# Two transformer blocks on eight cores: the end of layer 0's attention in another order, with one copy moved from ScalarE to VectorE

## The chip, the cores and the metric

The kernel runs as one program on all 8 NeuronCores of a Trainium2 chip. Each core computes 128 of the 1024 token rows of the output; no core talks to another. The time of a run is that of its slowest core, in device microseconds.

## What is computed

Two blocks one after the other, on x of shape (2, 512, 144) with a condition vector of 144 values for each of the 2 sequences:

```
mod = silu(c) @ ada_w + ada_b                       # shift, scale, gate for both halves
h = layer_norm(x, ln1) * (1 + scale) + shift
x = x + gate * (softmax(q k^T / 3) v) @ wo          # 16 heads of 9, over 512 tokens
h = layer_norm(x, ln2) * (1 + scale) + shift
x = x + gate * (gelu(h @ fc1) @ fc2)                # layer 0: 144 -> 576 -> 144
x = x + gate * sum_e cw_e * (gelu(h @ w1_e) @ w2_e) # layer 1: 4 experts, the best 2 of them
```

Layer 1 has the same attention with its own weights, and the mixture of experts in place of the single MLP.

## The kernel before, in words

A core holds its own tile of 128 tokens and the three others of its sequence, because layer 1's attention needs all 512 of them after layer 0. So layer 0 is computed for four query tiles (T = 4), layer 1 for one. Everything stays in the core's memories; no tile scheduler is used. Every engine has its own program, written in the order in which it runs, and the engines wait for one another by named semaphores. An engine's queue is strictly in order: what waits there holds up all that is written behind it.

**Layer 0's attention** is cut into 32 units, each a pair of heads of one query tile (8 units to a tile), and into 16 groups of two units. For a unit, TensorE first computes scores for the row maximum (`for_max`), VectorE takes the negative maximum (`mx`, L661), GpSimd writes it in bf16 parts into the queries (`max_parts`), TensorE transposes these queries again (`less_queries`, L1030, one group at a time, two transposes), VectorE copies them out (`qmT`, L666), TensorE computes the scores less the maximum (`less_max`, L994, 8 matmuls), ScalarE takes the exponential (`prob`, L459), and TensorE multiplies with the values (`group_outputs`, L1048, 16 matmuls to half a group). `less_max` runs LAG = 4 units behind `for_max`. The loop over i on TensorE interleaves all of this by i.

When a query tile w is through: ScalarE copies its outputs (`oS`), TensorE transposes them to tokens (`outputs_to_tokens`, L1060), VectorE divides by the sums (`outputs`: `rc` L674 and `o_tok` L676), TensorE transposes the heads (`tokens_to_heads`, L1067 and L1068, semaphore `heads_tr`), the result is copied to `oT` (`heads_out` on ScalarE, semaphore `oT_ev`), and TensorE projects (`project_heads`, L1079 and L1082). Tile 3, the last, has its own functions (`last_tokens_to_heads`, L1074 and L1075, and VectorE's `last_outputs`, whose copy is L740).

**Layer 0's MLP** comes in two halves of two tiles. Its first half starts under the end of the attention: VectorE normalises tiles 0 and 1 (`z`, `normalise` L593 for the 128 main features, `normalise_parts` L607 for the 16 others in six copies), TensorE transposes them (`transpose_z`, L841 and L848), VectorE computes the modulation (`columns(1)`: four operations L640 over `ada_m` and `ada_r`; `modulation(1)`: `ab_a`, `ab_p`, `ab_b`, L647 to L650), and applies it to the small part (`modulated_parts` L617 and L618, `tail_parts` L626 to L630), ScalarE applies it to the large one (`hT`, L407, `modulate(1, 0)`), and TensorE runs the up projection (L1149, L1151). On GpSimd the splitting of weights into parts (`split_weights`: TENSOR_SCALAR L269, TENSOR_TENSOR L271, each twice for a piece) runs beside all this from 72.9 to 79.2 us.

PSUM has 8 banks of 512 words. `other_bank` gives the bank of a group's query transposes, `PROJ_BANK`, `pv_bank` and others those of other work, and two users of a bank are kept apart by waits: in `less_queries` the group with g % 4 == 3 waits for `on`, that is for VectorE's `outputs` of the tile before.

The order of VectorE's queue behind its 32 maxima:

```
normalise(1, 0)
normalise_parts(1, 0)
outputs(0, 2, 3, pv_bank(0, 2 * NHG))
less_out(0, NGRP[0] - 1)
columns(1)
```

Of the kernel before, what the change touches and what calls it, by code (L numbers as in the profile page):

```python
# [11 lines left out]
P = 128  # L12
# [48 lines left out]
LAG, SLOTS = 4, 3  # L61
NU = (T * NPAIR, NPAIR)
NGRP = (T * NHG, NHG)
PROBS = 3
GD = (NHG - 1) * GW
# [6 lines left out]
KEYS1_BANK = ((0, 3), (1, 6))  # L72
V0_BANK = (4, 5)
GATE_BANK, GATE_COL = (6, 6, 1, 1), (0, D, 0, D)
LAST_BANK = 1
PROJ_BANK = ((6, 7, 6, 6), (7,))
UP_BANK = (4, 5, 0)
DOWN_BANK = (2, 3, 1, 7)
# [21 lines left out]

def other_bank(l, i):

    w = (i - LAG - 3) // NPAIR
    return 7 if w < 0 or l else 7 - w % 2


def two_blocks(nc, x, consts, ada_main, ada_tail, ada_gates, wqkv, w_tails, w_parts, wo, wo_tails, w1, w2, b2, out):
    ctx = ExitStack()
    with ctx:
# [21 lines left out]
        oT = sb("oT", [GD, 2, S])  # L131
# [51 lines left out]
        ps = ctx.enter_context(nc.psum_tensor("ps", [P, 8, 512], fp32))  # L183
# [7 lines left out]
        s = {n: sem(n) for n in NAMES}  # L191
        AT = "spv spp q_tr q_ev k_tr k0_ev k_ev mx_mm mx nm qm_tr qm_ev st ex pv os_ev ot on".split()
        a = [{n: sem(f"{n}{l}") for n in AT} for l in range(2)]
# [199 lines left out]
        def _(act):  # L393
# [106 lines left out]
            for k in range(NU[0]):  # L500
                exponential(0, k)
                if k == 1:
                    queries_out(0, 1, 0, NPAIR, 7, 2)
                if k == 5:
                    queries_out(0, 2, 0, 4, 7, 3)
                if k == 7:
                    queries_out(0, 2, 4, 8, 7, 4)
                if k in (9, 17, 25):
                    outputs_out(0, k // NPAIR - 1)
                if k == 13:  # L510
                    queries_out(0, 3, 0, 4, 6, 5, SU)
                if k in (13, 21, 29):
                    heads_out(k // NPAIR - 1)
                if k == 15:
                    act.wait_ge(s["x_new"], 1)
                    queries_out(0, 3, 4, 8, 6, 6, SU)
# [46 lines left out]
        def _(v):  # L563
# [40 lines left out]
            def normalise_parts(n, u):  # L604

                for t in tiles_of(n, u):
                    v.tensor_scalar(z[:, t, P:P + RP].rearrange("p (n d) -> p n d", n=NPART)[:, :, 0:DT],  # L607
                                    X[:, t, P:D].unsqueeze(1).broadcast_to([P, NPART, DT]), mv[:, t, 0:1], rstd[:, t:t + 1],
                                    ALU.subtract, ALU.mult).then_inc(ln[n]["zr"], 1)
# [22 lines left out]
            def columns(n):  # L632

                v.wait_ge(s["ada1_in" if n else "ada0_in"], 32)
                v.wait_ge(s["cols_0"], 1)
                for k in range(2):
                    r = TAIL_ROWS[n] if k else P
                    for m in range(2):
                        col = (ada_r if k else ada_m)[0:r, n, m, :]
                        v.scalar_tensor_tensor(col, col, 1.0, silu_row[0:r, :], ALU.mult, ALU.mult,  # L640
                                               accum_out=cols[0:r, n, k, m:m + 1]).then_inc(s["cols_v"], 1)
# [21 lines left out]
            def less_out(l, g):  # L663
                q = a[l]
                v.wait_ge(q["qm_tr"], g + 1)
                v.tensor_copy(qmT[:, g % 2, :, :].rearrange("p n s -> p (n s)"), psb[other_bank(l, 2 * g + 3)][:, 0:2 * P]).then_inc(q["qm_ev"], 1)  # L666
# [53 lines left out]
                if i == 28:  # L720
                    variance_eps(1, 0)
            normalise(1, 0)
            normalise_parts(1, 0)
            outputs(0, 2, 3, pv_bank(0, 2 * NHG))
            less_out(0, NGRP[0] - 1)
            columns(1)
            modulation(1)
            modulated_parts(1, 0)
# [98 lines left out]
        def _(pe):  # L827
# [7 lines left out]
            def transpose_z(n, u):  # L835
                ts = tiles_of(n, u)
                if n == 0:
                    pe.wait_ge(s["consts_in"], 16)
                for k, t in enumerate(ts):
                    pe.wait_ge(ln[n]["z"], TU * u + k + 1)  # L840
                    last = pe.transpose(ps[:, Z_BANK[n][u], k * P:(k + 1) * P], z[:, t, 0:P], idf[:, :])  # L841
                    if n not in PART_NORMS:
                        last = pe.transpose(ps[0:2 * RG, ZT_BANK[n][u], k * P:(k + 1) * P], z[:, t, P - k * RG:P - k * RG + 2 * RG], idf[:, :])
                last.then_inc(ln[n]["zt"], 1)
                if n in PART_NORMS:
                    for k, t in enumerate(ts):
                        pe.wait_ge(ln[n]["zr"], TU * u + k + 1)
                        last = pe.transpose(ps[0:RP, ZT_BANK[n][u], k * P:(k + 1) * P], z[:, t, P:P + RP], idf[:, :])  # L848
                    last.then_inc(ln[n]["ztr"], 1)
# [148 lines left out]
            def less_queries(l, g):  # L998
                q = a[l]
                j, m = divmod(g, NHG)  # L1000
                pe.wait_ge(q["nm"], 2 * g + 2)
                if l == 0:
                    if g == 0:
                        pe.wait_ge(q["k_ev"], 2)
                    elif g == 1 or j == 3 and m == 3:
                        pe.wait_ge(q["qm_ev"], g)
                    if g == 2:
                        pe.wait_ge(q["q_ev"], 2)
                    if g in (4, 5):
                        pe.wait_ge(q["q_ev"], g - 1)  # L1010
                    if g >= 6:
                        w = (g - 6) // NHG
                        if g % NHG == 2:
                            pe.wait_ge(q["os_ev"], w + 1)
                        elif g % NHG == 3:
                            pe.wait_ge(q["on"], 2 * (w + 1))
                        elif g % NHG == 0:
                            pe.wait_ge(s["oT_ev"], w + 1)
                            if w == 0:
                                pe.wait_ge(q["q_ev"], 5)  # L1020
                        else:
                            pe.wait_ge(s["x_new"], w + 1)
                            if w == 0:
                                pe.wait_ge(q["q_ev"], 6)
                elif g == 0:
                    pe.wait_ge(q["q_ev"], 2)
                else:
                    pe.wait_ge(q["qm_ev"], g)
                for pp in range(2):
                    last = pe.transpose(psb[other_bank(l, 2 * g + 3)][:, pp * P:(pp + 1) * P],  # L1030
                                        qk[:, 0, j, 4 * m + 2 * pp:4 * m + 2 * pp + 2, :], idb[:, :])
                last.then_inc(q["qm_tr"], 1)
# [63 lines left out]
            keep_warm(3, 3)  # L1096
            keys(0)
            values(1)
            for i in range(NU[0] + LAG):
                if i < NU[0]:  # L1100
                    for_max(0, i, 1 if 1 <= i <= LAG + 2 else 0)
                if i == 0:
                    keys(1)
                if i == 1:
                    gate_row(0)
                if i == 2:
                    keys(2)
                if i == 3:
                    gate_row(1)
                if i == 4:  # L1110
                    keys(3)
                if i == 6:
                    pe.wait_ge(a[0]["spp"], NSPLIT_K * (NHG - 1) + NSPLIT_Q)
                    pe.wait_ge(a[0]["qm_ev"], 2)
                    queries(0, 1, 0, NPAIR, 7)
                if i == 10:
                    pe.wait_ge(a[0]["spp"], NSPLIT_K * (NHG - 1) + 2 * NSPLIT_Q)
                    pe.wait_ge(a[0]["qm_ev"], 4)
                    queries(0, 2, 0, 4, 7)
                if i == 12:  # L1120
                    pe.wait_ge(a[0]["qm_ev"], 5)
                    queries(0, 2, 4, 8, 7)
                if i >= LAG + 3:
                    group_outputs(0, *divmod(i - LAG - 3, 2))
                if i in (16, 24, 32):
                    outputs_to_tokens(0, i // NPAIR - 2)
                if i in (18, 26, 34):
                    tokens_to_heads(i // NPAIR - 2)
                if i == 18:
                    pe.wait_ge(a[0]["spp"], NSPLIT_K * (NHG - 1) + 3 * NSPLIT_Q)  # L1130
                    queries(0, 3, 0, 4, 6, SU)
                if i == 20:
                    pe.wait_ge(a[0]["qm_ev"], 9)
                    queries(0, 3, 4, 8, 6, SU)
                if i in (20, 28):
                    project_heads(i // NPAIR - 2)
                if i >= LAG:
                    less_max(0, i - LAG)
                if i % 2 and 0 <= (i - 3) // 2 < NGRP[0]:
                    less_queries(0, (i - 3) // 2)  # L1140
                if i == NU[0] + 2:
                    pe.wait_ge(a[0]["ex"], NU[0] - LAG)
                    transpose_z(1, 0)

            def up_part(u, m, main):
                r = P if m < NM0 - 1 else R0
# [218 lines left out]
```

## Time and profile before

| what | us |
|---|---|
| median of 3 runs (lowest, highest) | 148.74 (148.35, 149.56) |
| the profiled execution, its own time | 149.97 |
| span of its slowest core, core 4, which the profile shows (granted clock 0.977) | 148.2 |
| spans of the other seven cores (granted clock 0.997 to 1.000) | 145.7 to 146.5 |
| busy on core 4: TensorE, VectorE, ScalarE, GpSimd | 127.9, 102.6, 77.4, 71.4 |

The span is from the first to the last instruction of a core; some 1.8 us of the time lie around it. The engines' busy times overlap, so a share of the span says little by itself; what counts is which engine's work ends last at a given place. The end of layer 0's attention lies at 70 to 84 us of the span.

### The profile page before, as it was taken

The numbers are of one execution on the slowest core, as the hardware profiler recorded it, in microseconds if no ns is written. First come the engines' busy times: TensorE is split into PE (matmuls) and PEld (weight loads), VectorE is DVE, ScalarE is ACT, GpSimd is POOL, SyncE is SP. The second block draws the span as 40 slices with busy tenths as digits, with TensorE's granted clock in tenths as the row PEclk, the third lists the DMA queues.
The fourth block names the chain that finished last, engine by engine and source line by source line (L and its number), as shares of the span: only waits on it lengthen the run. The fifth ranks groups of instructions, "written<-read, shape, count | busy, mean of one in ns | idle before, by whom it ended". The sixth has DMA issues, their size and how long they took to land.

```text
span 148.2 us, 4554 instructions; the slowest of 8 cores (145.7 to 148.2 us)
## 1 busy us (share of the span) xinstructions
PE 127.9 (86%) x1541; PEld 78.8 (53%) x1547; DVE 102.6 (69%) x248; ACT 77.4 (52%) x116; POOL 71.4 (48%) x160
## 2 busy tenths in 40 slices
PE   5879988789999888888999999897987797688993
PEld 1245645445555554445567486744742355337982
DVE  0573878688899777878978288458439959535651
ACT  4513563778895766566777411821571578501510
POOL 7412676778877777776473022110501249910200
PEclk9999999999999999999999999996589999999999
DMA  3867999439800000000000000000000000000000
GB/s 77 181 198 202 242 226 186 125 111 98 322 7 4 4 0 7 0 2 4 0 4 4 0 0 0 9 0 0 0 0 0 4 0 4 0 0 0 7 0 20
DMA packets 5592, 7.59 MB, mean 51 GB/s; under 512 B 349, under 2 KB 4608, under 8 KB 5341
## 3 DMA queue, kind: packets, MB, share of 16 engines
q1 hardware_dynamic: 5427, 7.16, 20.6%
q8 instruction: 13, 0.21, 0.6%
q10 hardware_dynamic: 144, 0.15, 0.3%
q14 instruction: 8, 0.07, 0.2%
HBM read 7.24 MB, written 0.07 MB: 49 GB/s over the span
## 4 chain that ended last, share of the span: by engine, by line
PE 40%; POOL 21%; DVE 15%; issue 14%; ACT 3%; DMA 3%; POOLq 1%; DVEq 1%; ACTq 0%
POOL wR L269 5%; PE ps L1048 4%; DVE mx L661 4%; PE ps L1281 4%; POOL wR L271 4%; POOL w_rest L271 4%; PE ps L1169 3%; PE ps L1251 3%; PE ps L994 3%; DMA X<-in_x 3%; PE ps L976 2%; PE ps L858 2%; PE ps L1149 2%; PE ps L833 2%; PE ps L934 2%
## 5 line engine op out<-in xcount | busy, mean ns | idle before, releaser
L661 DVE TENSOR_REDUCE mx<-ps 128x2 f32<-128x1024 f32 x40 | 48.0, 1222 | 6.7 <-PE ps L976 6.1
L459 ACT ACTIVATE prob<-ps 128x1024 f32<-128x1024 f32 x40 | 40.3, 1024 | 11.1 <-PE ps L994 10.1
L1048 PE MATMUL ps<-prob,vS 128*32 128x128 f32 x640 | 25.4, 278 | 0.7 <-ACT prob L459 0.7
L833 PE MATMUL ps<-warm 128*128 128x512 bf16 x58 | 18.6, 430 | 3.4 <-DVE warm L683 1.6
L1048 PEld LDWEIGHTS ps<-prob,vS 128*32 128x32 f32 x640 | 15.2, 109 | 8.4 <-issue 7.0
L994 PE MATMUL ps<-qmT,kT 56*128 56x128 bf16 x320 | 16.5, 218 | 1.6 <-DVE qmT L666 0.8
L976 PE MATMUL ps<-kT,qT 54*128 54x512 bf16 x80 | 15.8, 383 | 1.6 <-ACT prob L459 1.1
L262 POOL TENSOR_TENSOR rstd<-ve,minus_half 128x2 f32<-128x2 f32 (+1 forms) x7 | 4.9, 697 | 20.4 <-DVE ve L578 20.4
L994 PEld LDWEIGHTS ps<-qmT,kT 56*128 56x128 bf16 x320 | 9.7, 94 | 8.8 <-issue 8.3
L286 POOL CAST qk<-mx 128x4 bf16<-128x4 f32 x20 | 4.0, 200 | 16.7 <-DVE mx L661 14.8
L833 PEld LDWEIGHTS ps<-warm 128*128 128x128 bf16 x64 | 6.1, 106 | 9.9 <-issue 7.4
L269 POOL TENSOR_SCALAR wR<-w_rest,cst 102x288 bf16<-102x288 f32 (+1 forms) x20 | 10.3, 516 | 1.9 <-POOL w_rest L271 1.7
L212 POOL CAST qk<-qk 128x432 bf16<-128x432 f32 (+2 forms) x8 | 4.0, 505 | 12.0 <-ACT qk L401 11.8
L301 POOL TENSOR_TENSOR w<-w,gates 128x288 f32<-128x288 f32 (+1 forms) x12 | 9.1, 789 | 0.0
L1030 PE MATMUL ps<-idb,qk 128*128 128x128 bf16 x40 | 5.6, 221 | 3.6 <-POOL qk L288 3.4
L401 ACT ACTIVATE qT<-ps 128x512 bf16<-128x512 bf16 (+1 forms) x8 | 5.6, 703 | 5.6 <-PE ps L907 3.2
L666 DVE COPY qmT<-ps 128x256 bf16<-128x256 bf16 x19 | 5.4, 285 | 4.4 <-PE ps L1030 4.4
L401 ACT ACTIVATE kT<-ps 128x1024 bf16<-128x1024 bf16 (+1 forms) x7 | 6.8, 967 | 3.3 <-PE ps L927 3.0
L407 ACT ACTIVATE hT<-ps,ab_b,ab_a 128x256 f32<-128x256 f32 (+1 forms) x7 | 3.7, 547 | 9.0 <-PE ps L841 5.2
L271 POOL TENSOR_TENSOR wR<-w_rest,wR 102x288 bf16<-102x288 f32 (+1 forms) x10 | 7.4, 744 | 1.5
L271 POOL TENSOR_TENSOR w_rest<-w_rest,wR 102x288 f32<-102x288 f32 (+1 forms) x10 | 7.3, 734 | 1.5
L976 PEld LDWEIGHTS ps<-kT,qT 54*128 54x128 bf16 x80 | 4.2, 93 | 7.0 <-issue 5.9
(148 smaller groups left out, 221.2 us busy)
## 6 DMA issues: line engine op xcount, KB each, us to landing
w<-in_w SPq DMA_DIRECT2D x1, 1296.0 KB, 20.9
w_m<-in_w SPq DMA_DIRECT2D x1, 1152.0 KB, 9.4
w_rest<-in_w_parts SPq DMA_DIRECT2D x1, 919.6 KB
ada_m<-in_ada_main SPq DMA_DIRECT2D x1, 435.0 KB
wq_m<-in_wqkv SPq DMA_DIRECT2D x2, 216.0 KB, 7.0
ada_r<-in_ada_tail SPq DMA_DIRECT2D x1, 346.6 KB
X<-in_x SPq DMA_DIRECT2D x2, 144.0 KB, 3.9
ada_g<-in_ada_gates SPq DMA_DIRECT2D x1, 288.0 KB
```

What stands on the lines that cost most here:

```text
L269: pool.tensor_scalar(part, rest, less[0:RP, 2 + n:3 + n], 1.0, ALU.mult, ALU.mult).then_inc(s["w_split"], 1)
L271: pool.tensor_tensor(part if n else rest, rest, part, ALU.subtract).then_inc(s["w_split"], 1)
L301: pool.tensor_tensor(to, to, by, ALU.mult).then_inc(s["gated"], 1)
L401: act.activation(out_, in_, ACT.Copy).then_inc(sem_, 1)
L459: act.activation(prob[:, g % PROBS, 2 * pp:2 * pp + 2, :, :], ps[:, b:b + 2, :].rearrange("p b (c q) -> p b c q", c=T), ACT.Exp, scale=1.0 ...
L661: v.reduce_max(mx[:, j % 2, 2 * n:2 * n + 2], ps[:, b:b + 2, :], AX.X, negate=True).then_inc(q["mx"], 1)
L833: mm(ps[:, bank, :], warm[:, 0:P], warm[:, :], start=True, stop=True)
L976: last = mm(ps[:, b + hh, :], qT[rows, j % 2, n, :], kT[rows, n, :], start=True, stop=True)
L994: last = mm(ps[:, b + hh, c * P:(c + 1) * P], kT[rows, k % NPAIR, c * P:(c + 1) * P], qmT[rows, g % 2, pp, :], start=True, stop=True)
L1030: last = pe.transpose(psb[other_bank(l, 2 * g + 3)][:, pp * P:(pp + 1) * P], qk[:, 0, j, 4 * m + 2 * pp:4 * m + 2 * pp + 2, :], idb[:, :])
L1048: last = mm(ps[RG * h:RG * (h + 1), bank, x * P:(x + 1) * P], vS[:, c, x, h, y * RG:(y + 1) * RG], prob[:, g % PROBS, h, c, :], start=(y = ...
L1281: last = mm(to, hm1[r0:r1, m * P:(m + 1) * P], w2_1[r0:r1, m, :], start=(lo == e * HID), stop=(lo + r1 - r0 == hi))
```

## The change

It rewrites the last four steps of TensorE's loop for layer 0 by hand, from the step that follows the last `for_max`. The scores of unit 29 and those of unit 31 come ahead of the work that stood before them: unit 29 ahead of half a group's outputs, unit 31 ahead of the head transposes of tile 2 and the z transposes. The last group's query transposes go to bank 5 instead of bank 6 and wait for the exponential of unit 27 instead of VectorE's `outputs`. The wait for that exponential ahead of the z transposes is dropped. The copy of tile 2's heads to `oT` goes from ScalarE, where it stood between the exponentials of units 29 and 30, to VectorE, where it stands behind `normalise_parts` and ahead of `columns(1)`; `normalise_parts` itself goes behind the last `less_out`. The work computed is the same.

```diff
-LAST_BANK = 1
+LAST_BANK, LAST_LESS_BANK = 1, 5
@@ other_bank
+    if l == 0 and i == NU[0] + 1:
+        return LAST_LESS_BANK
@@ scalar
-                if k in (13, 21, 29):
+                if k in (13, 21):
                     heads_out(k // NPAIR - 1)
@@ vector
             normalise(1, 0)
-            normalise_parts(1, 0)
             outputs(0, 2, 3, pv_bank(0, 2 * NHG))
             less_out(0, NGRP[0] - 1)
+            normalise_parts(1, 0)
+            v.wait_ge(s["heads_tr"], 3)
+            v.tensor_copy(oT[:, :, 2 * P:3 * P], ps[0:GD, PROJ_BANK[0][2], 0:2 * P].rearrange("p (k s) -> p k s", k=2)).then_inc(s["oT_ev"], 1)
             columns(1)
@@ less_queries
+                        elif g == NGRP[0] - 1:
+                            pe.wait_ge(q["ex"], NU[0] - LAG)
@@ tensor
-            for i in range(NU[0] + LAG):
-                if i < NU[0]:
-                    for_max(0, i, 1 if 1 <= i <= LAG + 2 else 0)
+            for i in range(NU[0]):
+                for_max(0, i, 1 if 1 <= i <= LAG + 2 else 0)
...
-                if i == NU[0] + 2:
-                    pe.wait_ge(a[0]["ex"], NU[0] - LAG)
-                    transpose_z(1, 0)
+            group_outputs(0, NGRP[0] - 4, 1)
+            outputs_to_tokens(0, 2)
+            less_max(0, NU[0] - 4)
+            less_max(0, NU[0] - 3)
+            group_outputs(0, NGRP[0] - 3, 0)
+            less_queries(0, NGRP[0] - 1)
+            group_outputs(0, NGRP[0] - 3, 1)
+            less_max(0, NU[0] - 2)
+            less_max(0, NU[0] - 1)
+            tokens_to_heads(2)
+            transpose_z(1, 0)
+            group_outputs(0, NGRP[0] - 2, 0)
```

How the instructions stand. TensorE before, from the oS transposes of tile 2 (`oS`) to the scores of unit 31: `qmT,kT` are scores less the maximum (8 rows to a unit, here units 28 to 31), `idb,qk` the last query transposes, `prob,vS` outputs, `cst,o_tok` head transposes, `cst,z` z transposes.

```order
L1060 MATMUL ps<-cst,oS 128x128 x2
L994 MATMUL ps<-qmT,kT 128x128 x8
L1048 MATMUL ps<-prob,vS 32x128 x8
L994 MATMUL ps<-qmT,kT 128x128 x8
L1030 MATMUL ps<-idb,qk 128x128 x2
L1048 MATMUL ps<-prob,vS 32x128 x8
L1067 MATMUL ps<-cst,o_tok 108x128
L1068 MATMUL ps<-cst,o_tok 37x128
L994 MATMUL ps<-qmT,kT 128x128 x8
L841 MATMUL ps<-cst,z 128x128 x2
L848 MATMUL ps<-cst,z 102x128 x2
L1048 MATMUL ps<-prob,vS 32x128 x8
```

TensorE now, from the same transposes:

```order
L1066 MATMUL ps<-cst,oS 128x128 x2
L998 MATMUL ps<-qmT,kT 128x128 x16
L1054 MATMUL ps<-prob,vS 32x128 x8
L1036 MATMUL ps<-idb,qk 128x128 x2
L1054 MATMUL ps<-prob,vS 32x128 x8
L998 MATMUL ps<-qmT,kT 128x128 x16
L1073 MATMUL ps<-cst,o_tok 108x128
L1074 MATMUL ps<-cst,o_tok 37x128
L845 MATMUL ps<-cst,z 128x128 x2
L852 MATMUL ps<-cst,z 102x128 x2
L1054 MATMUL ps<-prob,vS 32x128 x16
```

The scores come in pairs of units now, and the head transposes stand behind all four units, where they stood ahead of the last two. The scores of a unit k from 30 on wait for the exponential of unit k - 2.

VectorE before, from the last of the two normalisations of the main features to the first column product of the modulation:

```order
L593 TENSOR_SCALAR z<-X,mv,rstd 128x128
L607 TENSOR_SCALAR z<-X,mv,rstd 128x6x16 x2
L674 RECIPROCAL rc<-ps 128x16 [waits ot0]
L676 TENSOR_TENSOR o_tok<-ps,rc 128x144 [waits on0]
L666 COPY qmT<-ps 128x256 [waits qm_tr0]
L640 SCALAR_TENSOR_TENSOR ada_m,cols<-ada_m,silu_row 128x145 [waits ada1_in,cols_0]
```

VectorE now, over the same stretch:

```order
L595 TENSOR_SCALAR z<-X,mv,rstd 128x128
L676 RECIPROCAL rc<-ps 128x16 [waits ot0]
L678 TENSOR_TENSOR o_tok<-ps,rc 128x144 [waits on0]
L668 COPY qmT<-ps 128x256 [waits qm_tr0]
L609 TENSOR_SCALAR z<-X,mv,rstd 128x6x16 x2
L729 COPY oT<-ps 108x2x128 [waits heads_tr]
L642 SCALAR_TENSOR_TENSOR ada_m,cols<-ada_m,silu_row 128x145 [waits ada1_in,cols_0]
```

The copy of the heads, with its wait for TensorE's head transposes, now stands ahead of the modulation's columns.

## Rows read from the trace of the kernel before

**Rows 1.** The page, the chain that ended last: share of the span by engine.

```profile
PE 40%; POOL 21%; DVE 15%; issue 14%; ACT 3%; DMA 3%; POOLq 1%; DVEq 1%; ACTq 0%
```

**Rows 2.** The chain of waits in order of time: start, us, engine, tile, line.

```profile
74.24 0.29 PE ps L1030 x2
...
74.83 0.59 DVE ada_m L640 x4
...
82.26 0.29 PE ps L1074
```

**Rows 3.** VectorE's timeline: start, us, instruction, idle before and its releaser.

```profile
72.77 0.76 DVE L607 TENSOR_SCALAR z<-X,mv,rstd 128x96 f32<-128x96 f32 x2
...
74.62 0.29 DVE L666 COPY qmT<-ps 128x256 bf16<-128x256 bf16 x1 [0.53 <-PE ps L1030]
74.83 0.35 DVE L640 SCALAR_TENSOR_TENSOR ada_m<-ada_m,silu_row 128x145 f32<-128x145 f32 x1
...
75.34 0.83 DVE L640 SCALAR_TENSOR_TENSOR ada_r<-ada_r,silu_row 102x145 f32<-102x145 f32 x1
...
76.95 0.72 DVE L650 TENSOR_TENSOR ab_b<-ab_p,cols 128x2 f32<-128x2 f32 x1
77.85 0.54 DVE L617 TENSOR_SCALAR hR_parts<-ps,ab_a,ab_b 102x256 bf16<-102x256 f32 x1 [0.18 <-DVE ab_b L650]
...
81.69 0.31 DVE L676 TENSOR_TENSOR o_tok<-ps,rc 128x144 f32<-128x144 f32 x1
82.77 0.42 DVE L740 COPY oT<-ps 108x256 f32<-108x256 f32 x1 [0.77 <-PE ps L1075]
```

**Rows 4.** TensorE's timeline, 72 to 102 us.

```profile
72.83 0.40 PE L994 MATMUL ps<-qmT,kT 56*128 56x128 bf16 x8
73.15 0.65 PE L1048 MATMUL ps<-prob,vS 128*32 128x128 f32 x16
73.73 0.40 PE L994 MATMUL ps<-qmT,kT 56*128 56x128 bf16 x8
...
75.17 0.29 PE L1067 MATMUL ps<-cst,o_tok 128*108 128x128 f32 x1
75.30 0.27 PE L1068 MATMUL ps<-cst,o_tok 128*37 128x128 f32 x1
75.50 0.40 PE L994 MATMUL ps<-qmT,kT 56*128 56x128 bf16 x8
...
82.26 0.29 PE L1074 MATMUL ps<-cst,o_tok 128*108 128x128 f32 x1 [0.26 <-DVE o_tok L676]
...
101.09 2.02 PE L858 MATMUL ps<-wq_m,hT 128*128 128x288 f32 x4 [0.81 <-ACT hT L407]
```

**Rows 5.** ScalarE's timeline, 73 to 79 us.

```profile
73.32 1.94 ACT L459 ACTIVATE prob<-ps 128x1024 f32<-128x1024 f32 x2 [0.55 <-PE ps L994]
75.67 0.38 ACT L401 ACTIVATE oT<-ps 108x256 f32<-108x256 f32 x1 [0.40 <-PE ps L1068]
...
78.41 0.56 ACT L407 ACTIVATE hT<-ps,ab_b,ab_a 128x256 f32<-128x256 f32 x1
```

**Rows 6.** VectorE's timeline: the two kinds of operation without a neighbour on GpSimd.

```profile
86.98 0.30 DVE L640 SCALAR_TENSOR_TENSOR ada_r<-ada_r,silu_row 64x145 f32<-64x145 f32 x1
...
88.61 0.16 DVE L650 TENSOR_TENSOR ab_b<-ab_p,cols 128x2 f32<-128x2 f32 x1
```

**Rows 7.** GpSimd's timeline, 75 to 80 us: the two-input operations.

```profile
75.17 0.83 POOL L271 TENSOR_TENSOR wR<-w_rest,wR 102x288 bf16<-102x288 f32 x1
...
76.92 0.74 POOL L271 TENSOR_TENSOR w_rest<-w_rest,wR 102x289 f32<-102x289 f32 x1
...
78.48 0.73 POOL L271 TENSOR_TENSOR wR<-w_rest,wR 102x289 bf16<-102x289 f32 x1
```

**Rows 8.** Busy time by stretch on core 4: the granted clock stands behind POOL's.

```profile
100.00:106.00 6.00, 5.19 (x28) 3.19 (x27) 4.15 (x14) 1.60 (x4) 0.79 (x2) 0.61 0.00 0
```

**Rows 9.** Spans and granted clocks of the cores: core 0.

```profile
core 0: 146.1 us, clock 1.000
```

More of the change, by code:

```diff
@@ L1124, in _ @@
                     group_outputs(0, *divmod(i - LAG - 3, 2))
-                if i in (16, 24, 32):
+                if i in (16, 24):
                     outputs_to_tokens(0, i // NPAIR - 2)
-                if i in (18, 26, 34):
+                if i in (18, 26):
                     tokens_to_heads(i // NPAIR - 2)
@@ L1138, in _ @@
                     less_max(0, i - LAG)
-                if i % 2 and 0 <= (i - 3) // 2 < NGRP[0]:
+                if i % 2 and i >= 3:
                     less_queries(0, (i - 3) // 2)
-                if i == NU[0] + 2:
-                    pe.wait_ge(a[0]["ex"], NU[0] - LAG)
-                    transpose_z(1, 0)
+            group_outputs(0, NGRP[0] - 4, 1)
[10 more added lines that the diff above has]
+            group_outputs(0, NGRP[0] - 2, 0)
             def up_part(u, m, main):
```

## The prediction

> **What bounds the kernel now.** I read the page's shares of the chain first: TensorE holds the most of it and VectorE 15% [rows 1]. No engine is the bound over the whole run, so the stretch of the change has to be read by itself. The chain of waits, in order of time, gives that stretch away: it goes from the last query transposes on TensorE at 74.24 us to VectorE at 74.83, stays on VectorE for over 7 us, and comes back to TensorE at 82.26, at the head transposes of the last query tile [rows 2]. The timeline of VectorE says the same: from the copy qmT at 74.62 (behind a wait of 0.53) to o_tok at 81.69, which ends at 82.00, no row is marked idle beyond the 0.18 between ab_b and the work that reads it [rows 3]. TensorE's timeline says how near the other path is: it waited only 0.26 us for that o_tok [rows 4]. So two paths run side by side here, VectorE's queue the later one by 0.26 us. After 82.26 everything goes through TensorE: the projection, the residual, down, the second half of the MLP all stand behind that wait. A delay of VectorE's queue between 74.62 and 82.00 is therefore paid in full; an advance is worth at most about 0.26 us.
>
> **The change, step by step.** Units are numbered as in the code; times are those of the profiled core.
>
> *TensorE, scores.* Up to the scores of unit 28 nothing moves: the oS transposes keep their place, and scores 28 theirs at 72.83 [rows 4]. A unit of scores takes 0.33 us of the queue, half a group of outputs 0.57 (72.83 to 73.15; 73.15 to 73.73, by the starts [rows 4]). Now scores 29 follow at 73.16, the half group at 73.49, and the last query transposes at 74.06. Before they started at 74.24 [rows 2], because they waited for the normalised heads of tile 2 to release the bank; in bank 5 they wait only for the exponential of unit 27, done before 73.32 [rows 5]. Gain 0.18 us. VectorE copied qmT 0.38 after their start before (74.24 to 74.62, [rows 2, 3]), so now at 74.44 to 74.73. Its handoff to TensorE costs some 0.25 us (82.00 to 82.26), so scores 30 start at 74.98 instead of 75.50 [rows 4], 0.5 us earlier.
>
> *TensorE, head transposes.* Scores 31 wait for the exponential of unit 29. Units 28 and 29 run back to back on ScalarE from 73.32 and end at 75.26 [rows 5]; unit 28 starts where it did, so this end is fixed. With a handoff of about 0.15 (an estimate between the 0.10 from TensorE's 75.57 to ScalarE's copy at 75.67, [rows 4, 5], and the 0.25 above) scores 31 run at 75.41, and the head transposes, which now stand behind them, start at 75.74, against 75.17 before. They took 0.40 to their end (75.17 to 75.57, [rows 4]), so they end at 76.14: **0.57 us later than before**.
>
> *The copy oT.* It leaves ScalarE (0.38 us at 75.67, [rows 5]) and comes to VectorE (0.42 us, as the copy of the same shape at 82.77, [rows 3]). On ScalarE the gain is real but buys nothing: unit 30's exponential moves half a microsecond ahead, unit 31's likewise, and then ScalarE waits for the modulation. On VectorE the price is not the 0.42 us. The queue is in order, and the copy stands **ahead of columns(1)**, whose first row began at 74.83. Now: the copy waits until 76.14 + 0.11 = 76.25 (the same short handoff), and columns(1) begins 0.34 later (a following instruction starts 0.08 before the end of such a one), at 76.59. That is **1.76 us later** than 74.83. What can be put into the gap is normalise_parts, now behind the qmT copy, at 74.65 to about 75.4 (0.76 for both, [rows 3]); it needs no place of its own, and from 75.4 to 76.25 VectorE stands idle. Before it stood at 72.77 and filled time ahead of the wait at 74.62. The move is costed at nothing because the wait for the heads hides it; without that wait it would cost its 0.67 us of queue between the qmT copy and columns(1).
>
> *What follows on VectorE.* From 74.83 to the end of ab_b at 77.67 were 2.84 us. Two rows in it are stretched: ada_r 0.83 at 75.34, and ab_b 0.72 at 76.95. The same operations undisturbed take 0.30 and 0.16 [rows 6]. Both end with a GpSimd TENSOR_TENSOR of weight splitting: 75.17 + 0.83 = 76.00 against 76.17, and 76.92 + 0.74 = 77.66 against 77.67 [rows 7]. So an operation of VectorE with two SBUF inputs waits here until such a GpSimd operation has ended; that cost 0.53 + 0.56 = 1.09 us. The Trainium skill (SBUF — State Buffer, Who interferes with whom) says that the port pair which the two engines share is held for the whole instruction, and that a VectorE instruction with two SBUF inputs contends with a GpSimd one that reads SBUF. The trace agrees by these two ends (76.17 and 77.67); by the rule the delay would be 1.7, and 0.67 if it met no such instruction. GpSimd's own work does not move: its last two are at 76.92 to 77.66 and 78.48 to 79.21 [rows 7]. Columns(1) at 76.59 runs its second operation into the first of these and loses about 0.55 again; the first tiny operations of the modulation come at about 78.4 and 78.5, and meet the second, which ends at 79.21. So ab_b ends at about 79.4 instead of 77.67: **1.7 us later**. Both ends are kept: if neither lock were met, ab_b would end at 76.59 + 2.84 - 1.09 = 78.34, 0.67 later; if both cost a little more, 1.85 later. I take 1.7, because the rows of GpSimd lie where these operations will fall.
>
> *From there to TensorE.* The split of the modulated rows, the residual of tile 2 and the heads of tile 3 took 77.85 to 82.00 in one piece, each waiting for the one before on its own engine, so they shift by the same 1.7; o_tok ends at 83.7 and the last head transposes start at **83.96**. TensorE meanwhile: its queue reaches the last group's outputs about 0.1 us earlier, waits some 0.5 us for hT (ScalarE's modulation, 78.41 before, now behind ab_b at about 79.5), then stands for about 1.6 us ahead of 83.96. Its own gains of 0.1 to 0.2 us vanish in these waits. The oS copy of ScalarE stays at about 80.0, behind the modulation, and isn't late.
>
> **Sum.** Copy and its wait 1.76, locks met at another phase -0.06, TensorE's reordering 0: +1.7 us. The profiled execution took 149.97 us (span 148.2 and 1.8 around it, untouched): 151.7. The median of the runs shown is 148.74, lower by 1.2 since the slowest core of the profile lost some 2 us at a low clock [rows 8, 9]; so **150.4 us**.
>
> **Rivals.**
> *A, the locks are missed (shift 0.67 to 1.3 us).* If GpSimd's splits end earlier by half a microsecond, because VectorE no longer makes them wait at 75.17 (0.83 instead of 0.74), or if the operations interleave, VectorE regains up to 1.09. For it: the columns at 76.59 start in a gap of GpSimd. Against: one of the two following TENSOR_TENSORs is always within 0.2 us. Time 149.4 to 150.0.
> *B, not slower: TensorE's order is what counts.* Then the earlier score units decide: query transposes 0.18 earlier, a further 0.1 to 0.2 of idle in TensorE's queue closed, and nothing lost. It needs the heads' copy on VectorE to be done no later than 0.26 us after the old start of columns(1), so the head transposes would have to end by about 74.6; they can't before scores 31, which follow an exponential that ends at 75.26. Only if the profile puts VectorE's queue on the path wrongly (say, the wait at 82.26 was for something else) does it hold. Time 148.4 to 148.6.
> *C, a lower clock on top.* On this core TensorE's granted clock was 0.61 in the 6 us from 100 [rows 8], after a stretch of transposes with a wait of 0.81 us for hT [rows 4]; the core ended 2.1 us behind core 0 (146.1), whose clock was 1.000 [rows 9]. The new waits of 0.5 and 1.6 us lie within 5 us of each other. A fall there on some core costs its share of 2.1 us: 151.5 to 152.5. Against: the stretch of the change itself ran at the full 2.4 GHz. The Trainium skill (TensorE: Matmul & The Clock Gate, What's actually happening) says that throttled is the default and activity releases it; the row of low clock agrees, and no row here shows a wait as long as 1.6 us.
>
> **How the numbers follow.** Forecast (1.4 to 1.9 us more, 150.1 to 150.7): 0.68. A 0.14, B 0.05, C 0.13. The range takes in A at its low end (149.3) and the cheaper half of C at its high end (151.9); B and the other half of C, 0.12, are left out. A measurement of this kernel tells about 1% (1.5 us) from no change, so slower by over 1% begins at 150.23. The forecast lies just above; three quarters of it and all of C count as slower: 0.51 + 0.13 = 0.64. The rest of the forecast, A and most of B are within 1%: 0.34. Faster by over 1% has no mechanism that could give it: 0.02.
>
> **What would show it.** In the changed kernel: query transposes some 0.2 us and scores 30 some 0.5 earlier; the heads' copy on VectorE starting about 1.5 us after the qmT copy ends, 0.8 to 0.9 of it idle on TensorE's head transposes; the first ada_m row about 1.7 us later; hT late, with TensorE waiting ahead of the up projection; a wait of about 1.6 us ahead of the last head transposes where 0.26 stood. If that last wait is under 0.5 us, the whole forecast is wrong, and B holds. If it is about 0.8, A holds. If the clock falls between 80 and 90, C.

## The result: slower, by the late queue that was forecast and by a clock that was not

| | before | changed |
|---|---|---|
| median, us | 149.15 (4 runs, 148.35 to 149.70) | 154.8 (4 runs, 152.9 to 160.91); a fifth run, 152.04, is in the ratio below |
| ratio of the undisturbed runs | | 1.0267, 95% interval 1.0151 to 1.0382 |
| the same again, later | 149.13 (16 runs) | 154.77 (6 runs), 1.0332, 1.0243 to 1.042 |
| span of a core with granted clock 1.000, median | 145.8 | 147.4 |

The sign is that of the forecast (150.4), the size is not: by the medians 5.6 us were lost, not 1.7, and by the two ratios 4.0 and 5.0. The runs of the changed kernel are partly marked as disturbed, since one die is longer than the other in them; the ratios above leave these out, while the medians and the counts of cores below take every run, in every kernel alike, also those in which all four cores of one die fell together (three of the baseline, one of e4, one of e10, four cores each time).

The first view is that of the cores. It shows two different losses:

```profile
core 0: 159.1 us, clock 0.914
core 1: 150.5 us, clock 0.975
core 2: 147.3 us, clock 1.000
...
core 5: 149.2 us, clock 0.989
```

Core 2 never left the full clock, and is 1.5 us above the 145.8 that such a core takes before. Cores 1 and 5 have lost something more. (Core 0 runs late as a whole: its clock fell behind the same wait, which ends at 89.92 there, and also at 40 to 60 us and at 112 to 120 us, where nothing is changed. Core 7, 150.8 us at 0.977, had its low clock at 40 to 60 us only. I take no sizes from these two.) I take the two losses one after the other.

**The late queue, on core 2.** TensorE's timeline, to be read against [rows 4]; the scores of two units stand in one row now:

```profile
71.96 0.62 PE L998 MATMUL ps<-qmT,kT 56*128 56x128 bf16 x16
...
74.02 0.92 PE L998 MATMUL ps<-qmT,kT 56*128 56x128 bf16 x16
74.87 0.32 PE L1073 MATMUL ps<-cst,o_tok 128*108 128x128 f32 x1
...
79.33 1.10 PE L1163 MATMUL ps<-hT,w_m 128*128 128x256 f32 x4 [0.70 <-ACT hT L409]
...
83.01 0.29 PE L1080 MATMUL ps<-cst,o_tok 128*108 128x128 f32 x1 [1.49 <-DVE o_tok L678]
```

Cores start at slightly different times, so I measure from the scores of unit 28 (72.83 before, 71.96 here). Scores 30 came 2.67 us behind them and come 2.06 behind now; the head transposes came 2.34 and come 2.91 behind, 0.57 later, as worked out. The last head transposes came 9.43 behind and come 11.05 behind: **1.62 us later**, with a wait of 1.49 us where 0.26 stood.

VectorE's timeline of the same core, against [rows 3]:

```profile
73.48 0.29 DVE L668 COPY qmT<-ps 128x256 bf16<-128x256 bf16 x1 [0.68 <-PE ps L1036]
73.68 0.69 DVE L609 TENSOR_SCALAR z<-X,mv,rstd 128x96 f32<-128x96 f32 x2
75.40 0.42 DVE L729 COPY oT<-ps 108x256 f32<-108x256 f32 x1 [1.03 <-PE ps L1074]
75.75 0.30 DVE L642 SCALAR_TENSOR_TENSOR ada_m<-ada_m,silu_row 128x145 f32<-128x145 f32 x1
...
75.97 0.85 DVE L642 SCALAR_TENSOR_TENSOR ada_m<-ada_m,silu_row 128x145 f32<-128x145 f32 x1
...
77.75 0.72 DVE L652 TENSOR_TENSOR ab_b<-ab_p,cols 128x2 f32<-128x2 f32 x1
```

The copy waits 1.03 us for the head transposes with the columns behind it. The first column starts 3.79 us behind the scores of unit 28 (2.00 before): 1.79 later. ab_b ends 6.51 behind them (4.84 before): 1.67 later.

ScalarE's timeline answers to [rows 5]: four exponentials in one piece without the copy between them, and then a wait, as the modulation is not there:

```profile
72.45 4.01 ACT L461 ACTIVATE prob<-ps 128x1024 f32<-128x1024 f32 x4 [0.54 <-PE ps L998]
78.62 0.57 ACT L409 ACTIVATE hT<-ps,ab_b,ab_a 128x256 f32<-128x256 f32 x1 [2.16 <-DVE ab_b L652]
```

**The clock, on core 1.** Busy time by stretch; behind the five engines stand the granted clock, the DMA share and GB/s. Core 1 first, then core 2:

```profile
82.00:85.00 3.00, 2.04 (x11) 1.07 (x11) 1.03 (x4) 0.64 (x2) 0.00 (x0) 0.99 0.00 0
85.00:88.00 3.00, 3.00 (x12) 2.54 (x11) 1.54 (x9) 0.71 (x2) 0.44 (x1) 0.50 0.00 0
88.00:91.00 3.00, 3.00 (x15) 3.00 (x14) 1.80 (x11) 0.00 (x0) 0.31 (x1) 0.50 0.00 0
91.00:94.00 3.00, 2.80 (x14) 1.87 (x14) 1.05 (x3) 0.92 (x3) 0.92 (x2) 0.87 0.00 0
...
85.00:88.00 3.00, 3.00 (x23) 2.73 (x22) 1.93 (x12) 0.75 (x3) 0.76 (x1) 1.00 0.00 0
```

Both cores wait the same 1.48 to 1.49 us, up to 83.0. Two microseconds later core 1 stands at 0.50, which is 1.2 GHz, for over 6 us; core 2 does not. What this costs is seen in the same eight matmuls of the down projection on core 1, and on core 2:

```profile
85.96 2.29 PE L1183 MATMUL ps<-w,hm 128*128 128x144 f32 x8
...
85.57 1.25 PE L1183 MATMUL ps<-w,hm 128*128 128x144 f32 x8
```

A core that falls here shows a mean clock of 0.975 or 0.976 and ends at about 150.5, 3.1 us behind one that does not. Some fall more than once: of the 25 cores of the changed kernel, in 11 runs, that show a mean clock below 0.985, 10 are at 0.966 or less and end at 151.8 or later. The second fall of one of them is in a trace, that of e11 (the changed kernel again), on core 7, in the place where cores also fall before the change [rows 8]:

```profile
85.00:88.00 3.00, 3.00 (x11) 2.39 (x11) 0.90 (x4) 1.12 (x3) 0.00 (x0) 0.51 0.00 0
...
106.00:109.00 3.00, 3.00 (x10) 1.34 (x9) 1.95 (x6) 0.03 (x1) 0.00 (x0) 0.50 0.00 0
```

### The profile page after: what moved, and what is told of

The parts are those of the page before. It is cut to its first block, busy times and chain, and to the rows that moved or that the text cites. A ratio compares the mean times of both kernels' runs of the same rounds, so it can differ in the third digit from the quotient of the medians.

```text
span 159.1 us, 4559 instructions; the slowest of 8 cores (147.2 to 159.1 us)
## 1 busy us (share of the span) xinstructions
PE 138.1 (87%) x1547; PEld 85.6 (54%) x1547; DVE 102.9 (65%) x249; ACT 76.9 (48%) x115; POOL 71.4 (45%) x160
## 4 chain that ended last, share of the span: by engine, by line
PE 52%; DVE 13%; POOL 12%; issue 12%; ACT 4%; DMA 4%; SPq 1%; DVEq 0%; POOLq 0%; ACTq 0%
PE ps L1054 6%; DVE mx L663 5%; PE ps L1183 4%; PE ps L998 4%; DMA ada_r<-in_ada_tail 4%; POOL wR L271 4%; PE ps L862 3%; PE ps L1295 3%; PE ps L980 3%; PE ps L837 3%; POOL wR L273 3%; POOL w_rest L273 3%; PE ps L1265 3%; ACT prob L461 3%; PE ps L911 2%
## 5 line engine op out<-in xcount | busy, mean ns | idle before, releaser
L1054 PE MATMUL ps<-prob,vS 128*32 128x128 f32 x640 | 26.0, 285 | 0.7 <-ACT prob L461 0.7
L837 PE MATMUL ps<-warm 128*128 128x512 bf16 x64 | 21.3, 444 | 2.9 <-DVE warm L685 1.6
L1054 PEld LDWEIGHTS ps<-prob,vS 128*32 128x32 f32 x640 | 15.7, 111 | 8.7 <-issue 7.5
L862 PE MATMUL ps<-wq_m,hT 128*128 128x288 f32 (+1 forms) x16 | 6.9, 571 | 2.3 <-ACT hT L409 2.3
```

Of the source, the lines that this page charges most:

```text
L837: mm(ps[:, bank, :], warm[:, 0:P], warm[:, :], start=True, stop=True)
L862: mm(ps[:, QKV_BANK[l][t], k0:c1], hT[:, u, (t % TU) * P:(t % TU + 1) * P], wq_m[:, l, k0:c1], start=True, stop=False)
L1054: last = mm(ps[RG * h:RG * (h + 1), bank, x * P:(x + 1) * P], vS[:, c, x, h, y * RG:(y + 1) * RG], prob[:, g % PROBS, h, c, :], start=(y = ...
```

## The experiments

All were run against the kernel before on the same chip. This table takes each core of each run as a sample; "fallen" is a mean granted clock below 0.985. The baseline, three times, had 14 of 184, 14 of 224 and 12 of 128 cores fallen, and 145.8 on cores at 1.000. This count takes a fall wherever it lies. Where it lies is seen in the traces: with the wait of 1.48 to 1.49 us (changed, e11, e4), 8 of 24 cores fell 1.7 to 2.3 us behind the end of that wait; in the traces of the nine other kernels none of 72 cores fell there. The mean clock agrees: the 0.975 or 0.976 of a core with that one fall stands on 20 of the 152 cores of those two kernels, changed and e4, and on none of the 1216 others.

| kernel | median (before, same chip) | ratio, 95% | core at 1.000 | wait ahead of last heads | cores fallen |
|---|---|---|---|---|---|
| changed, and again | 154.8 (149.15), 154.77 (149.13) | 1.027, 1.033 | 147.4 | 1.49 | 25 of 88 |
| e4, delay only | 153.31 (148.52) | none | 147.4 | 1.48 | 17 of 64 |
| e1, both waits filled | 150.75 (148.52) | 1.0159 (1.012 to 1.0198) | 147.4 | 0.19 | 3 of 48 |
| e6, second filled | 150.4 (148.83) | 1.0127 (1.0054 to 1.0199) | 147.6 | 0.19 | 2 of 48 |
| e3, columns first | 149.05 (148.52) | 1.0029 (0.9994 to 1.0064) | 145.8 | 0.61 | 7 of 96 |
| e5, copy on ScalarE | 148.64 (148.52) | 0.9999 (0.9962 to 1.0036) | 145.8 | 0.63 | 3 of 96 |
| e7, queue in old order | 149.16 (149.13) | 1.0024 (0.9981 to 1.0067) | 146.2 | 0.72 | 5 of 96 |
| e8, half the delay | 149.14 (148.83) | 1.0035 (0.9992 to 1.0078) | 146.15 | 0.61 | 7 of 96 |
| e9, e5 with splits later | 148.32 (148.83) | 0.9965 (0.9923 to 1.0008) | 145.5 | 0.17 | 6 of 96 |
| e10, before with splits later | 148.49 (148.83) | 0.997 (0.9927 to 1.0013) | 145.6 | 0.17 | 8 of 104 |

**e1: fill the waits.**

```diff
+            keep_warm(3, 2)
             pe.wait_ge(ln[1]["h"], 1)
             up_main_features(0, range(2))
...
+            keep_warm(3, 6)
             last_tokens_to_heads(0)
```

> The changed kernel with matmuls on the constant warm tile put into TensorE's two new waits: two of them (0.22 us each at full clock) ahead of the first up projection, six ahead of the last head transposes. They write bank 3, which nobody uses then; the results are the same. Theory 1 (the order makes VectorE's queue 1.6 us late, and the wait of 1.5 us that this opens on TensorE makes the granted clock fall on some cores, of which the slowest sets the time): the cores at clock 1.000 keep their 147.2 to 147.5 us, no core falls behind that wait, and the median goes from 154.8 to the sum of the prediction, about 149.15 + 1.6 = 150.8. Theory 2 (the clock falls have nothing to do with the wait: chance, or the pairs of scores that run without a gap): two or three cores fall as before, median 153 or more.

Theory 1. TensorE's timeline of core 2 has the wait filled, and the last head transposes no earlier:

```profile
81.42 1.46 PE L837 MATMUL ps<-warm 128*128 128x512 bf16 x6
83.07 0.29 PE L1080 MATMUL ps<-cst,o_tok 128*108 128x128 f32 x1 [0.19 <-issue]
```

The cores at 1.000 stay at 147.4, so the filling took nothing off the late queue; 4 us of the median are gone all the same. The one core under 0.985 in its trace, core 6, fell where cores fall before the change too:

```profile
85.00:88.00 3.00, 3.00 (x22) 2.42 (x20) 1.22 (x7) 1.34 (x3) 0.12 (x1) 1.00 0.00 0
...
103.00:106.00 3.00, 3.00 (x11) 1.35 (x10) 2.05 (x6) 0.04 (x1) 0.00 (x0) 0.50 0.00 0
```

**e4: the delay alone, in the old order.**

```diff
             less_out(0, NGRP[0] - 1)
+            v.reduce_max(scratch[:, 0:1], qk32[...], AX.X).then_inc(s["delayed"], 1)
+            v.reduce_max(scratch[:, 1:2], X[:, 0:2, :]..., AX.X).then_inc(s["delayed"], 1)
             columns(1)
```

> The kernel before, in its old order throughout, with two maxima over SBUF data (1152 and 288 values a row, about 1.55 us together, into a tile that nobody reads) ahead of VectorE's columns of the modulation. It isolates the lateness of VectorE's queue from every other part of the change. Theory 1: a wait of about 1.5 us ahead of the last head transposes, cores at clock 1.000 end 1.3 to 1.7 us later than before, and some cores fall to the lower clock behind the wait: median 152 to 155, like the changed kernel. Theory 2 (the new order of scores on TensorE brings the falls): every core keeps clock 1.000 about as often as before, median 150.5 to 150.9.

Theory 1. VectorE's timeline of core 4 shows the two extra operations, 1.62 us to the first column:

```profile
73.83 1.34 DVE L727 TENSOR_REDUCE scratch<-qk 128x1 f32<-128x1152 f32 x1
75.09 0.44 DVE L728 TENSOR_REDUCE scratch<-X 128x1 f32<-128x288 f32 x1
75.45 0.30 DVE L641 SCALAR_TENSOR_TENSOR ada_m<-ada_m,silu_row 128x145 f32<-128x145 f32 x1
```

and TensorE's the wait, with the old score order ahead of it:

```profile
79.10 1.10 PE L1152 MATMUL ps<-hT,w_m 128*128 128x256 f32 x4 [0.24 <-ACT hT L408]
...
82.77 0.29 PE L1077 MATMUL ps<-cst,o_tok 128*108 128x128 f32 x1 [1.48 <-DVE o_tok L677]
```

Cores 2 and 3 fell to 0.50 at 85 to 91 us. 147.4 and 17 of 64 fallen: the changed kernel's two losses, with nothing of its reordering. Only one of the eight runs was without a fallen core; its time, 149.94, is the late queue nearly by itself. The wait for hT is 0.24 here, on cores 2 and 3 too, where the changed kernel has 0.70.

**e3: the same copy behind the columns.**

```diff
             normalise(1, 0)
+            normalise_parts(1, 0)
             outputs(0, 2, 3, pv_bank(0, 2 * NHG))
             less_out(0, NGRP[0] - 1)
-            normalise_parts(1, 0)
+            columns(1)
             v.wait_ge(s["heads_tr"], 3)
             v.tensor_copy(oT[:, :, 2 * P:3 * P], ...)
-            columns(1)
```

> The changed kernel with its TensorE order and its copy on VectorE, but the small-feature normalisation back ahead of the heads' reciprocal and the copy behind the four column products instead of ahead of them. Theory 1: the wait for the head transposes is then covered by the columns; of the delay of 1.6 us only the copy itself stays, 0.34 us, less the 0.2 us that the last query transposes gained, so the wait ahead of the last head transposes is 0.3 to 0.5 us, no new clock falls, 149.0 to 149.6. Rival (the copy on VectorE costs by itself wherever it stands, through contention or because the projection of tile 2 waits): 150 or more.

In the range of theory 1 (149.05): the copy on VectorE costs nothing that can be measured once the columns, which wait for nobody, stand ahead of it. The wait was 0.61, longer than expected, because TensorE now reaches the place earlier, not because o_tok is late.

**e5: the copy back on ScalarE, behind unit 30.**

```diff
-                if k in (13, 21):
+                if k in (13, 21, 30):
                     heads_out(k // NPAIR - 1)
```

with VectorE's queue as before.

> The changed kernel's TensorE order (scores in pairs, query transposes in bank 5), with VectorE's queue as before and the copy on ScalarE, behind the exponential of unit 30 instead of ahead of it. Theory 1: nothing delays VectorE; the last query transposes are 0.2 us earlier and so is all that follows on VectorE, down to the last head transposes: 148.8 to 149.2, the same as before or 0.1 to 0.3 us faster on the cores at clock 1.000. Rival (TensorE's new order costs something itself, by later head transposes or by its effect on the clock): 149.8 or more.

The median lies just under the expected range and is the same as before; the cores at 1.000 gained nothing. So TensorE's new order costs nothing, and its 0.27 us on VectorE (the columns follow the qmT copy of group 14 by 2.50 us instead of 2.77) went somewhere. VectorE's timeline of core 3 shows where:

```profile
71.02 0.28 DVE L668 COPY qmT<-ps 128x256 bf16<-128x256 bf16 x1
...
73.75 0.52 DVE L642 SCALAR_TENSOR_TENSOR ada_m<-ada_m,silu_row 128x145 f32<-128x145 f32 x1
...
74.42 0.83 DVE L642 SCALAR_TENSOR_TENSOR ada_r<-ada_r,silu_row 102x145 f32<-102x145 f32 x1
...
75.36 0.41 DVE L649 SCALAR_TENSOR_TENSOR ab_a<-cols,cst 128x2 f32<-128x2 f32 x1
...
75.95 0.72 DVE L652 TENSOR_TENSOR ab_b<-ab_p,cols 128x2 f32<-128x2 f32 x1
```

Four operations are stretched (0.52, 0.83, 0.41, 0.72), where before it was above all two [rows 3]. From the qmT copy of group 14 to the end of ab_b it is 5.65 us, against 5.61 before, where that copy is

```profile
72.06 0.28 DVE L666 COPY qmT<-ps 128x256 bf16<-128x256 bf16 x1
```

So the 0.27 us were lost again in the waits for GpSimd: the end of ab_b sits on the end of GpSimd's operation (76.67 against 76.65 on this core). That became theory L, which e7 to e10 test.

**e6: only the second wait filled** (the six matmuls alone).

> The changed kernel with matmuls on the warm tile only in the second of its two waits, the six ahead of the last head transposes; the wait of 0.7 us for hT stays empty. If the second wait (1.5 us) alone opens the clock's fall: like the kernel with both filled, median 150.5 to 151.0, about one core in sixteen at a lower clock. If the two waits act together: falls stay frequent, median 151.5 or more. Cores at clock 1.000: 147.4 in either case.

Filling the second wait is enough: the wait of 0.69 us for hT is still in its trace, and 2 of 48 cores fell. And e4 has the falls with 0.24 us for hT. So it is the second wait that matters. The median came 0.1 us below the expected range; the cores at 1.000 (147.6) are those of e1 within what the sample can tell.

**e8: half the delay** (the same edit as e4 with 288 and 144 values a row).

> The kernel before with two short maxima (288 and 144 values a row, about 0.6 us together) ahead of VectorE's columns of the modulation. Theory L (the end of ab_b is set by the GpSimd TENSOR_TENSOR that runs beside it, so a lateness of up to about 0.6 us is swallowed by the shorter lock): ab_b ends as before, cores at clock 1.000 stay at 145.8 to 146.0, no change in the median (148.5). Rival (lateness is paid one for one): cores at clock 1.000 at 146.4, median 149.1 to 149.4; or, if it meets the next GpSimd operation instead, 147.3 like the longer delay.

Between the two theories: 146.15 on cores at 1.000 is above theory L's range and under the rival's 146.4, and the median of 149.14 is the rival's. VectorE's timeline, core 4:

```profile
75.31 0.68 DVE L641 SCALAR_TENSOR_TENSOR ada_m<-ada_m,silu_row 128x145 f32<-128x145 f32 x1
...
77.00 0.64 DVE L648 SCALAR_TENSOR_TENSOR ab_a<-cols,cst 128x2 f32<-128x2 f32 x1
...
77.81 0.17 DVE L651 TENSOR_TENSOR ab_b<-ab_p,cols 128x2 f32<-128x2 f32 x1
78.16 0.55 DVE L618 TENSOR_SCALAR hR_parts<-ps,ab_a,ab_b 102x256 bf16<-102x256 f32 x1 [0.18 <-DVE ab_b L651]
```

The extra operations take 0.57 us, and the cores end 0.35 later. ab_b is short here: GpSimd's operation stretched ab_a ahead of it instead, and what follows ab_a is paid after the lock. So a lateness is swallowed in part, not whole as I had expected.

**e7: the changed VectorE queue under the old TensorE order.** The edit is the VectorE and ScalarE part of the change alone.

> TensorE's order and the banks of the kernel before, with the changed VectorE queue alone: the small-feature normalisation behind the last qmT copy, the heads' copy on VectorE ahead of the columns, none on ScalarE. The head transposes end 0.57 us earlier than in the changed kernel, so the columns start 1.2 us later than before instead of 1.76. Theory L (GpSimd's two-input operations set the end of the modulation): the columns then fall between two of them, ab_b ends about 0.45 us later than before, the wait ahead of the last head transposes is 0.7 us, too short for new clock falls; cores at clock 1.000 at 146.2 to 146.4 and a median of 149.0 to 149.4. Rival (lateness is paid one for one): a wait of 1.45 us, 146.9 to 147.1 on those cores, falls as frequent as in the changed kernel, median 152 or more. Either way the part of the 1.6 us above it belongs to the later head transposes, that is to TensorE's order.

Theory L, with two sizes off: the columns start 1.03 us later than before instead of 1.2 (74.77, behind scores 28 at 71.74), and ab_b ends 0.35 later instead of 0.45. VectorE's timeline of core 2, and GpSimd's:

```profile
74.42 0.43 DVE L727 COPY oT<-ps 108x256 f32<-108x256 f32 x1 [0.25 <-PE ps L1070]
...
76.08 0.50 DVE L647 SCALAR_TENSOR_TENSOR ab_a<-cols,cst 128x2 f32<-128x2 f32 x1
...
76.76 0.17 DVE L650 TENSOR_TENSOR ab_b<-ab_p,cols 128x2 f32<-128x2 f32 x1
```

```profile
75.73 0.83 POOL L271 TENSOR_TENSOR w_rest<-w_rest,wR 102x289 f32<-102x289 f32 x1
```

TensorE's, with the head transposes:

```profile
71.74 0.40 PE L996 MATMUL ps<-qmT,kT 56*128 56x128 bf16 x8
...
73.92 0.29 PE L1069 MATMUL ps<-cst,o_tok 128*108 128x128 f32 x1
```

The copy waits only 0.25 us, ab_a ends right behind GpSimd's 76.56, ab_b is free, and the wait ahead of the last heads is 0.72. The cores at 1.000 end 0.4 us later than before (146.2). The other 1.2 us of the changed kernel's 1.6 come from the pair of VectorE's queue and TensorE's order: the changed kernel's head transposes come 2.91 us behind scores 28 and e7's 2.18, 0.73 later, and that pushes ab_b onto GpSimd's last operation.

**e9 and e10: GpSimd's last splits later**, in e5 and in the kernel before:

```diff
             max_parts(0, 15)
+            pool.wait_ge(s["mod_v"], 6)
             split_experts(6)
             split_experts(7)
```

> The kernel with the changed TensorE order and the copy on ScalarE behind unit 30's exponential (VectorE's queue as before), and in addition GpSimd's last two pieces of weight splitting made to wait until the modulation of layer 0's second half is computed (mod_v). They are not needed before the end of layer 1. Theory L (these pieces block VectorE's two-input operations for over 1.5 us in this stretch, and so set the time at which the last head transposes can start): VectorE's four columns and the modulation take 1.8 us instead of 3.2, the wait of 0.63 us ahead of the last head transposes goes, cores at clock 1.000 end at 145.1 to 145.4 instead of 145.8, median 147.9 to 148.2. Rival (something else bounds there, or the splits then block the split of the modulated rows as much): 145.7 or more, no difference.

> The kernel before, in its old order, with GpSimd's last two pieces of weight splitting made to wait until that modulation is computed. In the old order TensorE stands only 0.26 us behind VectorE at the last head transposes, so theory L gives no more than that: cores at clock 1.000 at 145.5 to 145.6, median 0.1 to 0.3 us below before. Rival: no change, or up to 0.5 us slower, if the splits now block the operations on the modulated rows.

The direct test of the lock. VectorE's timeline of e9, core 4:

```profile
73.90 0.30 DVE L643 SCALAR_TENSOR_TENSOR ada_m<-ada_m,silu_row 128x145 f32<-128x145 f32 x1
...
75.34 0.16 DVE L653 TENSOR_TENSOR ab_b<-ab_p,cols 128x2 f32<-128x2 f32 x1
76.07 0.54 DVE L620 TENSOR_SCALAR hR_parts<-ps,ab_a,ab_b 102x256 bf16<-102x256 f32 x1 [0.57 <-PE ps L851]
...
78.25 0.90 DVE L633 SCALAR_TENSOR_TENSOR hR_parts<-hR_parts,cst,hR 102x256 bf16<-102x256 bf16 x1
```

Columns and modulation, with no neighbour on GpSimd, take 1.60 us (73.90 to 75.50) where they took 2.84. Theory L's mechanism holds, and its price doesn't: VectorE then waits 0.57 us for the z transposes, and pays 0.4 us in L633 to the splits that came later. The cores at 1.000 end at 145.5 (e9) and 145.6 (e10), 0.3 and 0.2 below before; e9 missed its 145.1 to 145.4, and its median by 0.1; e10's cores are in their range, and its median is 0.34 below before where 0.1 to 0.3 was expected. Both intervals hold 1, so neither is shown to be faster than before; e9 has the lowest median of all that ran.

**e11: the changed kernel again.**

> The changed kernel once more, unaltered, for a second sample of how many cores fall: 147.4 on cores at clock 1.000, about a quarter of all cores at a lower clock and nearly every run with one at least, median 152 to 155. If falls were chance on that chip at that hour: fewer than one core in ten, median about 150.5.

147.35 on cores at 1.000, 14 of 48 fallen, one at least in each of six runs: not the chance of an hour.

## Why the prediction was wrong

- *VectorE's queue is on the path, TensorE 0.26 behind.* Right: e4 adds 1.62 us to that queue and nothing else, and the cores end 1.6 us later.
- *Query transposes 0.18 earlier, by the other bank.* Measured 0.29 (1.12 us behind scores 28 instead of 1.41), and 0.28 in e5, which has the bank but leaves normalise_parts where it was. The tenth more is in the scores: the two units in a row take 0.55 us of the queue (71.96 to 72.51), not twice 0.33.
- *Head transposes 0.57 later; copy of the heads 3.42 us behind scores 28; columns at 3.76.* Measured 0.57, 3.44, 3.79.
- *Scores 30 half a microsecond earlier.* Measured 0.61.
- *The locks are met again, shift 1.7.* Right in size (1.67 at ab_b, 1.62 at the last heads), and in which operations: the second column took 0.85, and ab_b 0.72. The reason I gave was good, that GpSimd's rows lie where the operations fall; e7 shows how much hung on it, where head transposes 0.73 us earlier than the changed kernel's gave 1.2 us less of loss. Rival A, that the locks are missed, was a live one, and decided by three quarters of a microsecond.
- *TensorE's waits 0.5 and 1.6.* Measured 0.70 and 1.49.
- ***The step that failed: "Sum. ... TensorE's reordering 0: +1.7 us", with the clock left to rival C at 0.13 and its price at a share of 2.1 us.*** The 1.7 is the time of a core that keeps its clock, and the result is that of the slowest of eight. Of the changed kernel's cores 25 of 88 fell; of the six of them that are in a trace, five fell behind the new wait. If the cores fall independently, all eight escape in 0.72 to the power 8, 7 runs of 100; 11 of 11 runs had a fallen core. The 0.13 is near the chance of a single core (one of the eight had fallen in the trace before), and the prediction gives no other working for it. The price was too low as well. One fall costs 3.1 us here, because TensorE is nearly always busy while it lasts (8.80 of the 9.00 us from 85 to 94 on core 1). The 2.1 was read from the fall of [rows 8], where it was busy for 5.19 of 6.00 us; at baseline a core with a mean clock of 0.977 ends at 147.4, only 1.6 above one at full clock. And in 8 of the 11 runs the slowest core had a mean clock of 0.964 or less, so more than one fall.
- How the loss divides. The time is the slowest core's span and 1.8. Before, 149.15 - 1.8 = 147.35, 1.5 above the 145.8 of a full clock; changed, 154.8 - 1.8 = 153.0, 5.6 above its 147.4. The late queue is 1.6 (147.4 - 145.8), and what is left of the 5.65 lost, 4.1, goes with the clock; by the two ratios (4.0 and 5.0 lost) it is 2.4 and 3.4. This share is what remains, not a separate measurement; that it goes with the clock is shown by e1 and e6, which give back 4.0 and 4.4 us by filling the waits alone.
- *Against C: "the stretch of the change itself ran at the full 2.4 GHz".* That row was of a stretch with a wait of 0.26, and no evidence for one of 1.5. The row of 0.61 [rows 8] behind a wait of 0.81 [rows 4] was the nearer one, and I had it. The Trainium skill (TensorE: Matmul & The Clock Gate, What's actually happening) says that activity is what releases the throttle; e1 and e6 agree as far as they go: with matmuls on constants in the wait, the fallen cores are 5 of 96 instead of 25 of 88.

What stays open: why one core falls and its neighbour, with the same wait, does not; why so many of the fallen cores fall a second time (10 of 25); and what makes a wait dangerous. Waits of 0.61 to 0.72 us here gave 22 fallen cores of 384 (e3, e5, e7, e8), no more than the baseline's 40 of 536, one of 1.48 to 1.49 gave 42 of 152. Lengths between were not tried. And the length alone may not decide: in six of the twelve traces one core of the eight fell between 100 and 106 us, within 0.3 us of the end of a wait of 0.81, that of [rows 4].

## What to carry to other kernels

In a queue that runs in order, an operation that has to wait costs what stands behind it: put it behind what waits for nobody (e3, where the columns stand ahead of the copy, can't be told from the kernel before). A new wait on TensorE is to be priced twice: what it shifts, and what a fall of the clock behind it costs, times the chance that any one of the cores takes it; where the wait can't be removed, a few matmuls on constants in it are cheap (e1, e6). And before counting a gain or a loss in VectorE's two-input operations, lay GpSimd's beside them in time.

## What the runs showed of the hardware

- A VectorE operation with two SBUF inputs ended right behind the GpSimd TENSOR_TENSOR beside it: 128x2 took 0.72 instead of 0.16, 102x145 0.83 instead of 0.30. So the end of VectorE's chain moves in steps: columns that start 0.27 earlier gave the cores nothing (e5), 0.57 later cost them 0.35 us (e8), 1.03 later cost 0.4 (e7), 1.79 later cost 1.6. The Trainium skill (SBUF — State Buffer, Who interferes with whom) has the exclusive hold of the shared port pair; the trace agrees, and e9 shows it by taking the neighbour away (1.60 us for the columns and the modulation instead of 2.84).
- TensorE's clock fell to 0.50 (1.2 GHz) some 2 us after the end of a wait of 1.5 us, in 8 of the 24 traced cores that had this wait. In seven of the eight it stayed there for over 6 us, although TensorE was fully busy (3.00 of 3.00 us in two stretches of core 1); core 5 came back after about half of that.
